# Weighing after seven and nine score matmuls in turn, a third set of probability buffers, and diagonal matmuls grouped by half step

**Trace summary.** The page is one execution under the profiler, slowest core; times in us unless marked ns, Lnnn a source line. Parts: engine busy times, 40 slices in busy tenths (PEclk is TensorE's granted clock), DMA queues, the critical chain, the costliest instruction groups (busy, mean ns, idle before and its releaser), DMA issues.

```text
span 7363.9 us, 84409 instructions
## 1 busy us (share of the span) xinstructions
PE 5764.2 (78%) x33472; PEld 3237.2 (44%) x33472; DVE 3987.3 (54%) x9362; ACT 2093.7 (28%) x3627; POOL 262.2 (4%) x228
## 2 busy tenths in 40 slices
PE   3787877878778787687876878768787687886888
PEld 1244542446434464344633446334463345633455
DVE  6554455545654546545465454654546545565455
ACT  1322223222233223232232322323214232141321
POOL 0000000000000000000000000000000000000000
PEclk9887777877778777786787877878778686786876
DMA  3000000000000000000000000000000000000000
GB/s 72 1 1 1 1 7 1 1 1 1 7 1 1 1 1 7 1 1 1 1 7 1 1 1 1 7 1 1 1 1 7 0 1 1 1 3 0 1 1 2
DMA packets 46008, 25.93 MB, mean 4 GB/s; under 512 B 40070, under 2 KB 44294, under 8 KB 45452
## 3 DMA queue, kind: packets, MB, share of 16 engines
q1 hardware_dynamic: 45580, 20.08, 1.2%
HBM read 15.66 MB, written 4.42 MB: 3 GB/s over the span
## 4 chain that ended last, share of the span: by engine, by line
PE 71%; DVE 21%; issue 3%; ACT 3%; DMA 1%; POOL 0%; SPq 0%; DVEq 0%; ACTq 0%
PE pair L728 14%; PE pair L544 8%; PE heads_bank L609 6%; PE pair L580 6%; PE pair L409 4%; PE pair L410 4%; PE pair L411 4%; PE pair L490 3%; PE pair L592 2%; DVE mc_t L1334 2%; PE pair L687 1%; PE turned_bank L544 1%; PE pair L554 1%; PE pair L811 1%; PE pair L723 1%
## 5 line engine op out<-in xcount | busy, mean ns | idle before, releaser
L930 ACT ACTIVATE prob_t<-pair 128x512 f32<-128x512 f32 (+3 forms) x1560 | 841.9, 576 | 1186.4 <-PE pair L580 483.6
L490 PE MATMUL pair<-identb,arena 128*128 128x128 bf16 x2304 | 265.3, 305 | 1083.5 <-ACT arena L911 700.7
L728 PE MATMUL pair<-whole,arena 128*128 128x64 f32 (+2 forms) x5760 | 1057.6, 362 | 0.0
L728 PEld LDWEIGHTS pair<-whole,arena 128*128 128x128 f32 (+2 forms) x5760 | 1008.5, 272 | 83.8 <-issue 70.9
L544 PE MATMUL pair<-arena 32*128 32x512 f32 (+3 forms) x3024 | 974.2, 643 | 18.8 <-DVE prod L1663 17.9
L1334 DVE TENSOR_REDUCE mc_t<-pair 128x1 f32<-128x512 f32 (+2 forms) x1080 | 642.4, 642 | 352.2 <-PE pair L544 248.6
L580 PE MATMUL pair<-q_t,arena 32*128 32x512 f32 (+3 forms) x2240 | 784.6, 640 | 4.3 <-DVE q_t L1352 4.2
L490 PEld LDWEIGHTS pair<-identb,arena 128*128 128x128 bf16 x2304 | 227.5, 140 | 1113.5 <-ACT arena L911 745.2
L1447 DVE TENSOR_TENSOR prod<-pair,rows 128x1024 f32<-128x1024 f32 (+2 forms) x192 | 188.2, 980 | 749.1 <-PE pair L728 749.1
L911 ACT ACTIVATE arena<-arena 128x512 bf16<-128x512 bf16 (+1 forms) x160 | 114.4, 715 | 1652.9 <-DVE arena L1300 1652.9
L409 PE MATMUL pair<-xt,w_ab 128*128 128x512 bf16 (+2 forms) x1200 | 518.4, 432 | 9.4 <-DVE prod L1663 4.6
(11 more groups left out here) (324 smaller groups left out, 8217.0 us busy)
## 6 DMA issues: line engine op xcount, KB each, us to landing
x<-in_x SPq DMA_DIRECT2D x16, 384.0 KB, 4.2
prob_t<-in_split SPq DMA_DIRECT2D x6, 512.0 KB, 3.4
whole<-in_whole SPq DMA_DIRECT2D x1, 2774.0 KB
skew<-prob_t SPq DMA_DIRECT2D x1, 2264.0 KB, 26.6
out<-rows SPq DMA_DIRECT2D x16, 128.0 KB, 1.9
scan_t<-skew SPq DMA_DIRECT2D x1, 1224.0 KB, 6.2
rope<-in_whole SPq DMA_DIRECT2D x8, 64.0 KB
prob_t<-in_split SPq DMA_DIRECT2D x16, 32.0 KB, 2.1
```

Source lines behind the costliest of these rows:

```text
L490: mm = pe.transpose(ps[:, s * 512 + t * P:s * 512 + (t + 1) * P], L.parts[:, src * NT + t, 2 * s:2 * s + 2, :].rearrange("p a d -> p (a d) ...
L728: mm = pe.matmul(o[:, e * 64:(e + 1) * 64], hid[0:rows, t * P:(t + 1) * P], w2, start=bias is None and e == 0 and k == 0, stop=True, skip_ ...
L930: act.activation(pb, ps, ACT.Exp, scale=0.25 if st == "causal" else 1.0).then_inc(*pair.free(st, i, "e", jt, h))
```

**Old kernel.**

- median of 3 runs: 7385.33 us
- profiled execution, its own time: 7365.75 us
- its span in the trace: 7363.9 us
- mean granted clock of TensorE: 0.777 of full speed
- TensorE matmul busy: 5764.2 us (78%)
- VectorE busy: 3987.3 us (54%)
- ScalarE busy: 2093.7 us (28%)
- exponentials (L930), mean of one: 576 ns
- weighing matmuls (L609): 461.1 us in 3584
- matmuls with the maxima (L592), to both kinds of buffer: 196.8 us in 512

**Task.**

```python
# tok, for (q from x_origin, k and v from x_emap) and again with x_lbp
dots = jnp.einsum('bhid,bhjd->bhij', q, k) * scale
attn = jax.nn.softmax(dots, axis=-1)
out = jnp.einsum('bhij,bhjd->bhid', attn, v)
...
# l1
attn = jnp.einsum('bhnd,bhmd->bhnm', q, k) * scale
diag_mask = jnp.eye(N, dtype=attn.dtype) * jnp.asarray(-1000000000.0, attn.dtype)
attn = attn - diag_mask
attn = jax.nn.softmax(attn / temperature[0], axis=-1)
out = jnp.einsum('bhnm,bhmd->bhnd', attn, v)
```

**Change tried.** The steps that weigh are lagged as before by six, but the weighing moves from the middle of a step to its end; in tok, in odd steps, it stands before the last score matmul. So in tok seven and nine score matmuls go between weighings, in turn. The probabilities get a third set of buffers, and ScalarE waits for the weighing of three steps earlier instead of two. The copy of the heads and the turning of the outputs come one step later. In a half step the diagonal matmuls of both "m" scores come first, then those of both "e" scores, then (l1) both matmuls with the maxima, which become a function of their own.

```diff
-        prob_t = sb("prob_t", [P, 4096])
+        prob_t = sb("prob_t", [P, 6144])
...
-        prob = [prob_t[:, 1024 * k:1024 * k + 1024] for k in range(4)]
+        prob = [prob_t[:, 1024 * k:1024 * k + 1024] for k in range(6)]
...
-            for step in range(4 * units + 8):
+            for step in range(4 * units + 9):
...
+                early = st == "tok" and step % 2
                 for half in range(2):
                     for j in range(2):
                         run("m", 0, 2 * half + j)
+                        if early and half and j:
+                            run("w", 6)
                         run("e", 5, 2 - 2 * half + j)
                     for j in range(2):
                         run("md", 0, 2 * half + j)
+                    for j in range(2):
                         run("ed", 5, 2 - 2 * half + j)
+                    for j in range(2):
+                        run("eq", 5, 2 - 2 * half + j)
                     if half == 0:
                         once("t", 4)
-                        run("w", 6)
-                once("o", 9)
-                once("s", 10)
+                if not early:
+                    run("w", 6)
+                once("o", 10)
+                once("s", 11)
...
-                        mm = pe.matmul(ps[:, 0:512], monesb[strip(h), :], qm_t[strip(h), i % 2, :], start=False, stop=True)
                     else:
-                        mm = pe.matmul(d, identb[:, :], causal_b[:, 1, :], start=False, stop=True)
-                    mm.then_inc(*pair.fill(st, i, "e", jt, h))
+                        pe.matmul(d, identb[:, :], causal_b[:, 1, :], start=False, stop=True).then_inc(*pair.fill(st, i, "e", jt, h))
+
+                def shifted_maxima(i, jt, h):
+                    if st == "l1":
+                        ps = pair.view_one(st, i, "e", jt, h)
+                        pe.matmul(ps[:, 0:512], monesb[strip(h), :], qm_t[strip(h), i % 2, :], start=False, stop=True)\
+                            .then_inc(*pair.fill(st, i, "e", jt, h))
...
-                                       prob[2 * (jt % 2) + s // 2][:, s % 2 * 512 + c0:(s % 2 + 1) * 512],
+                                       prob[2 * ((4 * i + jt) % 3) + s // 2][:, s % 2 * 512 + c0:(s % 2 + 1) * 512],
...
-                    if u >= 2 and h == 2:
-                        act.wait_ge(*prob_used.at(st, (u - 2) // 4, (u - 2) % 4))
+                    if u >= 3 and h == 2:
+                        act.wait_ge(*prob_used.at(st, (u - 3) // 4, (u - 3) % 4))
...
-                    pb = prob[2 * (jt % 2) + h // 2][:, h % 2 * 512 + c0:(h % 2 + 1) * 512]
+                    pb = prob[2 * (u % 3) + h // 2][:, h % 2 * 512 + c0:(h % 2 + 1) * 512]
```

**Outcome.** Change in run time: +1.2%.

The kernel after takes 7477.6 us (median of 4 runs, 7477.2 to 7477.8); its ratio to the kernel before is 1.0122, interval 1.0104 to 1.0139. It is slower by 1.2%, and above the predicted range by 18 us.

A forecast was written before the change was run, and what follows sets the result against it. TensorE was taken never to rest in the token attention, though not running at its best. Terms of -79, +46, +25, +10, about -20 and +8 us summed to -10 us, giving 7375 us, range 7300 to 7460.

The forecast's parts named there:

- Seven and nine score matmuls save a slot in two steps: Token attention: seven make two groups of score matmuls and nine make three, saving one slot of 0.98 us in two steps.
- The weighing waits about 1.4 us for the copy in the token attention, 1.9 us in l1: Weighing waits for one exponential and one copy, about 1.4 us; in l1 two exponentials and one copy, 1.9 us.
- A unit of four steps: Token attention: 14 slots of 0.98 us plus 1.32 us of turnings plus a 1.4 us stall, 16.4 us against 16.38 us.
- the step into which both turnings fall: Token attention: turning outputs and maxima falls inside a group of nine, giving 4 slots with two turnings.
- The end of the token attention gives back 20 us: End of the token attention: weighings that waited come later, about -20 us, though the wait for the copy is there already.
- 12 us less for the token attention: Token attention in the sum: +8 us for the stage, about -20 us at its end.
- The pairing of the matmuls with the maxima: l1: two maxima matmuls side by side save 0.31 us in 32 halves x 8 turns, -79 us.
- The 25 us for a PSUM half still being read: l1: the shorter half step meets a PSUM half still being read, +25 us.
- The later copy: l1: three stalls a turn of 1.9 us, each two exponentials and one copy, +46 us.
- Causal costs 10 us: Causal attention: one stall a turn, +10 us.
- the clock's fall in a wait as a way to slower: TensorE's clock falls in the new stalls; 4 us in each unit would give 7560 us; slower in all had chance 0.31.
- Stages that the change does not touch keep their time: Stages outside the edited attentions: the prediction's sum gave them no term.

**Why the prediction was wrong.**

The change was forecast to move next to nothing (7375 us, range 7300 to 7460) and made the kernel slower, 7477.6 us, ratio 1.0122 (1.0104 to 1.0139). The main cause is two lines of it: the copy of the heads and the turning of the outputs moved one step later, so that each unit's first weighing waits for a copy that ScalarE reaches only behind the exponential of the score matmul just in front. With both put back, and all the rest kept, the kernel takes 7123.9 us: these two lines turn a gain of 3.3% into a loss of 1.2%. Of their 354 us, 251 lie in the three attentions; about 95 lie in stages whose code is the same with and without them.

- **Seven and nine score matmuls save a slot in two steps: right.** Steps take 2.9 us with seven, where all took 3.93 us; with the copy put back, eight and eight in turn made the token attention 66 us longer than seven and nine.
- **The weighing waits about 1.4 us for the copy in the token attention, 1.9 us in l1: right.** The trace of after has 1.28 and 1.75 us idle, 134.3 us in 88 waits. A unit of four steps was put at 16.4 us and took 16.72 to 16.78; the step into which both turnings fall was the mis-sized one, 5.6 us where 5.24 was reckoned.
- **The end of the token attention gives back 20 us: wrong.** The wait for the copy is there in after too, 2.37 us where it had been 1.74, so nothing was gained. Here the sum had 12 us less for the token attention, and it took 20 us more. At the same clock the change moves the stage by nothing: with the change in the token attention alone it takes 147.6 or 150.8 us, as in the kernel before, by whether TensorE runs at 1.2 GHz for some 10 us more of it. The kernel before took the longer time in two turns, after takes it in all eight; this makes the 20 us.
- **l1: gain right, a cost that was not there.** The pairing of the matmuls with the maxima was put at -79 us; alone it brought l1 down by 75 us, and the later weighing by 15 us more. The 25 us for a PSUM half still being read did not occur. The later copy cost 60 us, 42 of them idle, where 46 were reckoned. Net -30 us, forecast -8.
- **Causal costs 10 us: mis-sized.** It cost 36 us. The wait was sized right, 1.49 us a turn, 12 us in all. But TensorE's clock falls to 1.2 GHz within it and stays there to the end of the stage: the next weighing takes 1.91 us instead of 1.05. With the copy back the stage takes 46.4 us a turn instead of 52.5. The wait alone does not do this: with six turnings of l1's heads done twice in after, four turns had the same wait without a fall behind it, and the rest of the stage took 6.3 us instead of 10.9. The prediction named the clock's fall in a wait as a way to slower, but priced the stage without it. (Its price for that way, 4 us in each unit and 7560 us, does not follow either: seven units in eight turns would make 224 us, so about 7600.)
- **Stages that the change does not touch keep their time: this is the step that failed most.** The sum had no term for them. They took 86 us more, 63 of them between l1 and causal, 42 of these in one run of 136 matmuls of the experts. These matmuls, issued without a gap, take 17.7, 23.2, 26.2 or 28.7 us, depending on when the clock falls from 2.4 to 1.2 GHz after they begin. The kernel before had 23.2 us in most of its turns, after 28.3 us or more in all. It is not the waits in l1 that do this: with the copy back there are none for the copy, and the products take 28.6 us. Nor is it l1's code: with the change in the token attention alone, l1 is as before, and the three times 17.7, 23.2 and 28.7 us occur side by side in one execution. What shows where the products fall against the clock as the cause is a shift of 0.43 us by two extra bias matmuls right in front of them: 28.6 us became 17.7 in five turns of eight, and the total fell by 27 us although work was added. In two turns with the same two matmuls the products began 0.25 us earlier against the clock's last rise, and stayed at 28.8 us.

The Trainium skill, page "TensorE: Matmul & The Clock Gate", section "Part 1: The HAM clock gate", says that the gate's rhythm runs free of the kernel, so that the same kernel has more or fewer slow matmuls by where its first one falls. This case's traces agree: 17.7 to 28.8 us for the same matmuls. That sentence of the Trainium skill is about the rise at the start of work; here it is the fall, in the midst of a run without a gap (28.31 us busy of 28.31, clock 0.59).

What stays open: why the clock falls at all in the midst of these products; which part of the change put them where they fall in after; and the 23 us in the other untouched stages, which were seen to move in the same way (284.4 or 291.9 us from causal to the next turn) but were not shifted by a run of their own.

**What to carry to other kernels.**

When a step of a pipeline is delayed, list for each engine what now stands in front of it in that engine's order: here a copy of 0.60 us, put behind one more exponential, made a weighing wait 1.28 us in six of eight units of the token attention, and with the turning of the outputs behind it cost 251 us in the three attentions. Time an order of work by its own stages first, and look at the granted clock of the stages behind before a total is believed: on this kernel a shift of less than 1 us moved unchanged stages by about 60 us, either way. A change that looks neutral or slower may hold a good part and a bad part; undoing one of them found 3.3% here.

**What the runs showed of the hardware that was not expected.**

- The expert products, 136 matmuls in a row, took 17.7 us when they began 9.27 to 9.34 us after TensorE's clock had last risen, 23.2 us at 9.22 to 9.27, 26.1 to 26.3 us at 9.4 to 9.6, 28.0 to 28.9 us at 8.2 to 9.1, and 24.8 to 25.1 us at 7.8 to 8.0 (all 128 turns of the 16 traces). So 0.43 us of added work shortened the stretch around them from 130.3 to 119.9 us in five turns of eight.
- Delays put in ahead of a rise of the clock did not arrive as they were: of 0.5 to 0.9 us on VectorE or TensorE, 0.2 to 0.4 us arrived at the expert products; of 1.45 us of VectorE's at the end of l1, which also kept TensorE idle, 3.1 to 3.3 us.
- A wait of 1.49 us in causal was followed by 1.2 GHz to the end of that stage in all eight turns of after; in four turns of after with six turnings of l1's heads done twice the same wait was followed by the full clock (the 60 matmuls from there on took 6.3 us instead of 10.9). None of the 48 waits of 1.28 us in the token attention of after, a stage with a mean clock of 0.95, was followed by a fall before its next one.
